# A graph network's attention pass: block sums kept in PSUM and copied out by ScalarE, masks of four steps at once on VectorE, transposed masks on ScalarE

## The edit

Two PSUM banks become one tensor of 1024 columns. Steps of one block of nodes accumulate in one bank (`start=False`), blocks with edges alternate between the banks, and after each step ScalarE copies the running sum to `acc`. A product with one column into column 508, with `start=True`, lets the other bank begin anew; it is issued in every step. The bank's column for each step is computed in the setup and read into registers on TensorE, VectorE and ScalarE. VectorE rescales the running sum in PSUM, once a batch. VectorE makes the masks of four steps in one operation (128x512). The transposed masks of four steps, which GpSimd made in one operation (L1124), are made by ScalarE in two (square of the distance, then one minus it, not below zero). The addition of the edge product is split in two, k first, v second, and the dot products wait for the first alone. The factors' product has a place in another bank (`pe_q[1]`), and a place in the order one step earlier. The edge weights of the first pass share memory with `q`. The core of the diff:

```diff
+    q = sb("q", [P, B * D])
+    weight = k["weight"] = q[:, 0:S]
...
+                e.tensor_copy(rank[:], quads[:, 4, :]).then_inc(ranked, 1)
+                e.wait_ge(ranked, 1)
+                e.tensor_scalar(rank[:], rank[:], 1, None, ALU.bitwise_and).then_inc(ranked, 1)
+                e.wait_ge(ranked, 2)
+                e.tensor_scalar(bank_row, rank[:], 512.0, None, ALU.mult)
...
-        mask = ph.sb("mask", [P, R, P])
-        apart = ph.sb("apart", [P, 2, P])
+        mask = ph.sb("mask", [P, 2 * QUAD, P])
+        apart = ph.sb("apart", [P, QUAD * P])
+        nought = ph.sb("nought", [1, P], BF16)
...
-        sums = [ph.psum("sum0"), ph.psum("sum1")]
+        sums = ph.stack.enter_context(nc.psum_tensor(f"{name}_sums", [P, 1024], F32))
...
-        factor = [bank[:, 3 * P:3 * P + H] for bank in sums]
+        factor = pe_q[1][:, D:D + H]
...
-                def pick_rows(c):
-                    e.wait_ge(spots_got[c // 2 % 2], 16 * (c // 4 + 1))
-                    if c >= 2:
-                        e.wait_ge(q_done, (c - 1) * QUAD)
-                    e.tensor_scalar(pick[:, c % 2, :], spots[:, c // 2 % 2, c % 2 * QUAD * P:(c % 2 + 1) * QUAD * P],
-                                    k["own"][:, 0:1], None, ALU.is_equal).then_inc(picked, 1)
...
-                    if i % QUAD == 2:
-                        pick_rows(i // QUAD)
...
+                def factors(i):
+                    n = i - LAG - 1
+                    if 0 < n < T and n % BATCH == 0:
+                        j = n // BATCH
+                        e.wait_ge(masked, n // QUAD + 1)
+                        e.wait_ge(drop_set, j)
+                        e.wait_ge(dots_done, min(i - 1, T))
+                        e.matmul(factor, mask[0:1, n % (2 * QUAD), :], scale[0:1, j % 2, :],
+                                 start=True, stop=True).then_inc(factor_done, 1)
...
+                def clear(at):
+                    e.matmul(sums[:, bass.ds(at + 508, 1)], nought[0:1, :], nought[0:1, 0:1], start=True, stop=True)
                 def sum_up(n):
-                    j = n // BATCH
-                    e.wait_ge(masked, n + 1)
-                    if n >= 2:
-                        e.wait_ge(added, n - 1)
-                    if n % BATCH == 0 and j:
-                        e.wait_ge(drop_set, j)
-                        e.matmul(factor[n % 2], mask[0:1, n % R, :], scale[0:1, j % 2, :], start=True, stop=True).then_inc(factor_done, 1)
+                    nonlocal bank
+                    if n == 0:
+                        e.wait_ge(nought_set, 1)
+                        clear(0)
+                        clear(512)
+                    else:
+                        e.wait_ge(taken, n)
+                        clear(512 - bank)
+                    bank = banks.at(n)
+                    e.wait_ge(masked, n // QUAD + 1)
                     e.wait_ge(weighed, n + 1)
-                    e.matmul(sums[n % 2][:, 0:VALS], mask[:, n % R, :], vals[:, n % R, :],
-                             start=True, stop=True).then_inc(summed, 1)
+                    if n % BATCH == 0 and n:
+                        e.wait_ge(rescaled, n // BATCH)
+                    e.matmul(sums[:, bass.ds(bank, VALS)], mask[:, n % (2 * QUAD), :], vals[:, n % R, :],
+                             start=False, stop=True, skip_group_check=True).then_inc(summed, 1)
...
+                    factors(i + 1)
...
+                def take_factors(i):
+                    n = i - LAG - 1
+                    if 0 < n < T and n % BATCH == 0:
+                        e.wait_ge(factor_done, n // BATCH)
+                        e.tensor_scalar(rescale[:], factor, 1.0, None, ALU.add).then_inc(factor_set, 1)
...
+                    e.tensor_tensor(kvj[:, i % 2, :, 0:C], kv[:, i % NG, 0:D].rearrange("p (h c) -> p h c", h=H),
+                                    pe_e[i % 2][:, 0:D].rearrange("p (h c) -> p h c", h=H), ALU.add).then_inc(kj_done, 1)
                     if i >= NV:
                         e.wait_ge(weighed, i - NV + 1)
-                    ka, va = i % 2, 2 + i % NV
-                    by_head_kv = "p t (h c) -> p t h c"
-                    e.tensor_tensor(kvj[:, ka:va + 1:va - ka, :, 0:C],
-                                    kv[:, i % NG, :].rearrange("p (t d) -> p t d", t=2).rearrange(by_head_kv, h=H),
-                                    pe_e[i % 2][:, 0:D].unsqueeze(1).to_broadcast([P, 2, D]).rearrange(by_head_kv, h=H),
-                                    ALU.add).then_inc(kvj_done, 1)
-                    e.wait_ge(kvj_done, i + 1)
+                    e.tensor_tensor(kvj[:, 2 + i % NV, :, 0:C], kv[:, i % NG, D:].rearrange("p (h c) -> p h c", h=H),
+                                    pe_e[i % 2][:, 0:D].rearrange("p (h c) -> p h c", h=H), ALU.add).then_inc(vj_done, 1)
+                    e.wait_ge(kj_done, i + 1)
                     e.wait_ge(q_done, i + 1)
+                    take_factors(i)
...
+                def make_masks(c):
+                    if c >= 2:
+                        e.wait_ge(summed, (c - 1) * QUAD)
+                    at = c % 2 * QUAD
+                    e.tensor_tensor(mask[:, at:at + QUAD, :], k["iota"][:].unsqueeze(1).to_broadcast([P, QUAD, P]),
+                                    k["local"][:, c * QUAD:(c + 1) * QUAD].unsqueeze(2).to_broadcast([P, QUAD, P]),
+                                    ALU.is_equal).then_inc(masked, 1)
+                def rescale_sums(n):
                     j = n // BATCH
-                    if n % BATCH == 0 and j:
-                        e.wait_ge(scale_done, j + 1)
-                        e.tensor_scalar(scale[:, j % 2, :], scale[:, j % 2, :], -1.0, None, ALU.add).then_inc(drop_set, 1)
-                def add_sums(n):
-                    j = n // BATCH
-                    rows = acc[:, bass.ds(where.at(n), VALS)]
-                    if n:
-                        e.wait_ge(added, n)
-                    e.wait_ge(summed, n + 1)
-                    if n % BATCH == 0 and j:
-                        e.tensor_scalar(rescale[:], factor[n % 2], 1.0, None, ALU.add).then_inc(factor_set, 1)
-                        e.wait_ge(factor_set, j)
-                        by_node = rows.rearrange("p (h c) -> p h c", h=H)
-                        e.tensor_tensor(by_node, by_node, rescale[:].unsqueeze(2).to_broadcast([P, H, HV]),
-                                        ALU.mult).then_inc(rescaled, 1)
-                        e.wait_ge(rescaled, j)
-                    e.tensor_tensor(rows, rows, sums[n % 2][:, 0:VALS], ALU.add).then_inc(added, 1)
+                    by_node = sums[:, bass.ds(banks.only(n - 1), VALS)].rearrange("p (h c) -> p h c", h=H)
+                    e.wait_ge(factor_set, j)
+                    e.wait_ge(taken, n)
+                    e.tensor_tensor(by_node, by_node, rescale[:].unsqueeze(2).to_broadcast([P, H, HV]),
+                                    ALU.mult).then_inc(rescaled, 1)
                 for i in range(END):
                     if i < T:
                         logits(i)
-                    if 0 <= i - LAG - 2 < T:
-                        add_sums(i - LAG - 2)
...
-                    if 0 <= i - LAG < T:
-                        drop_less_one(i - LAG)
+                    n = i - LAG + 1
+                    if 0 <= n < T and n % QUAD == 0:
+                        make_masks(n // QUAD)
+                    if 0 < n < T and n % BATCH == 0:
+                        drop_less_one(n // BATCH)
...
+                def how_far(c):
+                    at = c % 2 * QUAD * P
+                    e.wait_ge(spots_got[c // 2 % 2], 16 * (c // 4 + 1))
+                    if c:
+                        e.wait_ge(picked, c)
+                    e.activation(apart[:], spots[:, c // 2 % 2, at:at + QUAD * P], ACT.Square,
+                                 bias=k["own"][:, 0:1], scale=-1.0).then_inc(apart_done, 1)
+                def pick_rows(c):
+                    e.wait_ge(apart_done, c + 1)
+                    if c >= 2:
+                        e.wait_ge(q_done, (c - 1) * QUAD)
+                    e.activation(pick[:, c % 2, :], apart[:], ACT.Relu, bias=k["one"][:, 0:1], scale=-1.0).then_inc(picked, 1)
...
-                        e.activation(apart[:, n % 2, :], k["iota"][:], ACT.Square, bias=k["local"][:, n:n + 1],
-                                     scale=-1.0).then_inc(apart_done, 1)
-                        e.wait_ge(apart_done, n + 1)
-                        if n >= R:
-                            e.wait_ge(summed, n - R + 1)
-                        e.activation(mask[:, n % R, :], apart[:, n % 2, :], ACT.Relu, bias=k["one"][:, 0:1],
-                                     scale=-1.0).then_inc(masked, 1)
...
+                def take(n):
+                    rows, bank = acc[:, bass.ds(where.at(n), VALS)], sums[:, bass.ds(banks.at(n), VALS)]
+                    e.wait_ge(summed, n + 1)
+                    if n:
+                        e.wait_ge(taken, n)
```

(148 more changed lines are left out.)

## The computation

```python
q = (x @ Wq + bq).reshape(n, H, C)
k = (x @ Wk + bk).reshape(n, H, C)
v = (x @ Wv + bv).reshape(n, H, C)
e = (edge_attr @ We).reshape(-1, H, C)
kj = k[src] + e
vj = v[src] + e
logits = jnp.einsum('ehc,ehc->eh', q[dst], kj) / np.sqrt(C)
m = jax.ops.segment_max(logits, dst, num_segments=n)
ex = jnp.exp(logits - m[dst])
denom = jax.ops.segment_sum(ex, dst, num_segments=n)
a = ex / (denom[dst] + 1e-16)
agg = jax.ops.segment_sum(vj * a[:, :, None], dst, num_segments=n)
return agg.reshape(n, H * C) + x @ Ws + bs
```

## Where the time went without the edit

| | before |
|---|---|
| median of three runs, us | 5192.31 |
| the three runs, us | 5187.81, 5192.69, 5192.31 |
| the profiled execution, us: time, span | 5195.71, 5193.9 |
| busy share of the span: TensorE, its weight loads, VectorE, ScalarE, GpSimd | 83%, 63%, 81%, 57%, 60% |
| mean granted clock of TensorE, share of full speed | 0.931 |
| data moved by DMA | 924.14 MB, 178 GB/s |

### Its profile

How to read it: one execution, slowest core, us unless ns; L and a number is a source line. 1 busy time by engine, 2 the same in 40 slices (tenths; PEclk the granted TensorE clock), 3 DMA queues, 4 the chain that set the end, 5 groups by cost and what they waited for, 6 DMA issues and landing times. The chain is left out here.

```text
span 5193.9 us, 109571 instructions
## 1 busy us (share of the span) xinstructions
PE 4310.1 (83%) x17898; PEld 3284.3 (63%) x17898; DVE 4215.4 (81%) x21717; ACT 2963.0 (57%) x10810; POOL 3103.2 (60%) x2997
## 2 busy tenths in 40 slices
PE   2666666679899999999999988899999999999980
PEld 1444444445577777777777764577777777777750
DVE  5555555568799999999999976799999999999978
ACT  0000000013188887888888882188888888888881
POOL 5777777710466666666666640566666666666630
PEclk9888777789999999999999988999999999999985
DMA  2444444435677767777777744677766777777744
GB/s 68 118 118 118 118 117 118 117 100 170 189 215 207 206 204 206 209 206 215 207 207 205 211 146 137 206 211 209 211 207 206 211 208 211 204 208 211 212 123 149
DMA packets 587857, 924.14 MB, mean 178 GB/s; under 512 B 95202, under 2 KB 414696, under 8 KB 587189
## 3 DMA queue, kind: packets, MB, share of 16 engines
q0 software_dynamic: 171408, 540.40, 36.1%
q1 hardware_dynamic: 415782, 376.74, 24.1%
HBM read 845.44 MB, written 71.34 MB: 177 GB/s over the span
## 5 line engine op out<-in xcount | busy, mean ns | idle before, releaser
L1134 POOL DMA_INDIRECT e_kv<-kv,src x1664 | 1621.2, 974 | 688.1 <-issue 321.6
L1380 ACT ACTIVATE e_vals<-e_kvj,e_ex 128x65 f32<-128x65 f32 x6656 | 1750.3, 334 | 0.0
L1195 PE MATMUL e_sum<-e_vals,e_mask 128*128 128x260 f32 x3328 | 1076.2, 406 | 202.9 <-ACT e_vals L1380 202.5
L1239 DVE TENSOR_TENSOR e_kvj<-e_kv,e_e 128x512 f32<-128x512 f32 x1664 | 1123.6, 675 | 72.1 <-DMA e_kv<-kv,src 31.9
L1249 DVE CUSTOM_DVE_ANT_0 e_kvj<-e_kvj,e_q 128x64 f32<-128x64 f32 x6656 | 1075.3, 217 | 65.6 <-PE e_q L1156 5.0
L1146 PE MATMUL e_e<-e_we,e_ea 112*128 112x256 f32 x3328 | 1008.3, 384 | 32.0 <-DMA e_ea<-attr_tiles 15.7
L1156 PE MATMUL e_q<-q,e_pick 128*128 x3328 | 1001.4, 382 | 32.4 <-POOL e_pick L1124 31.6
L1147 PE MATMUL e_e<-e_we,e_ea 112*128 112x256 f32 x3328 | 991.4, 379 | 0.0
L1124 POOL TENSOR_SCALAR e_pick<-e_spots,own 128x512 f32<-128x512 bf16 x416 | 658.4, 1583 | 443.8 <-DMA e_spots<-locals 436.0
L488 PE MATMUL e_sum<-e_x,e_mask 128*128 x1664 | 584.5, 498 | 400.1 <-DMA e_x<-x_rows,e_src 283.2
L466 POOL DMA_INDIRECT e_x<-x_rows,e_src x783 | 743.0, 949 | 265.4 <-issue 172.8
(11 more groups left out here) (204 smaller groups left out, 3144.5 us busy)
## 6 DMA issues: line engine op xcount, KB each, us to landing
e_ea<-attr_tiles SPq DMA_DIRECT2D x1664, 112.0 KB
e_spots<-locals SPq DMA_DIRECT2D x208, 256.0 KB
e_kv<-kv,src POOLq DMA_INDIRECT x1664
kv<-n_proj_rows SPq DMA_DIRECT2D x98, 256.0 KB
n_x<-x_rows SPq DMA_DIRECT2D x98, 128.0 KB
e_block_cols<-cols SPq DMA_DIRECT2D x98, 128.0 KB
skip<-e_block_rows SPq DMA_DIRECT2D x98, 128.0 KB
n_skip<-skip SPq DMA_DIRECT2D x98, 128.0 KB, 2.2
```

The source lines that it names most:

```text
L1134: e.indirect_dma_start(out=kv[:, u, :], out_offset=None, **rows_of(kv_rows, k["src"][:, i:i + 1])).then_inc(kv_got[u], 16)
L1195: e.matmul(sums[n % 2][:, 0:VALS], mask[:, n % R, :], vals[:, n % R, :], start=True, stop=True).then_inc(summed, 1)
L1239: e.tensor_tensor(kvj[:, ka:va + 1:va - ka, :, 0:C], kv[:, i % NG, :].rearrange("p (t d) -> p t d", t=2).rearrange(by_head_kv, h=H), pe_e[ ...
L1380: by_weight = e.activation(vals[:, n % R, h * HV:(h + 1) * HV], kvj[:, 2 + n % NV, h, :], ACT.Copy, scale=ex[:, b % 2, h, r:r + 1])
```

## Measured

New time over old: 1.138, so slower.

The changed kernel took 5914.94 us (median of 8 runs, 5892.51 to 5925.24) against 5192.5 us (8 runs). The ratio is 1.138, 95% interval 1.1365 to 1.1402: slower by 722 us, where about 60 us less was forecast. The profiled execution's span is 5925.4 us.

What follows compares the result with a forecast made beforehand. TensorE and VectorE, both nearly full and waiting for each other, were taken to bound the edge passes. TensorE's 1.87 + 0.13 us plus 0.02 empty makes 2.02 us, 0.04 less; 1664 steps save about 60 us: 5130 us, range 4990 to 5270.

Steps and rivals of the forecast that it cites:

- That TensorE is nearly full in these passes and sets the pace in plain steps: Attention edge passes: TensorE busy 375.9 of 400 us; in plain steps four products back to back, about 1.74 us a step.
- That VectorE would save 85 ns a step: VectorE, edge passes: additions dropped and split, masks made once in four steps, -85 ns a step, more where independent operations overlap.
- That TensorE has 1.87 us of work a step and 0.19 us empty: TensorE before the change, edge passes: estimated 1.87 us of work a step, about 0.19 us empty, partly for ScalarE's values.
- That the relief pays with TensorE's empty time: Edge passes: VectorE's relief shortens only TensorE's empty time; if 0.02 us stays, a step takes 2.02 us, 0.04 less.
- That moving GpSimd's masks to ScalarE is level, as ScalarE had 69 of 400 us free: ScalarE, edge passes: swaps two masks a step for one copy and two wide operations in four steps, and stays level.
- The forecast's sum: TensorE's step in the edge passes: 1.87 + 0.13 = 2.00 us of work, 2.02 us if 0.02 us stays empty.
- That the clearing product costs 0.13 us a step: TensorE, edge passes: the one-column product ahead of each sum adds 0.13 us, raising work to 2.00 us a step.
- The strongest way to the slow side: Edge passes: clearing waits for ScalarE's copy, held at exponentials by VectorE's maxima; 2.12 us a step, about 5290 us; slower 0.30.

## Review

### Why the prediction was wrong

**The main cause.** The change made the kernel 722 us slower by two things in the two attention passes. First, the transposed masks moved to ScalarE, which runs its operations in the order of the program. ScalarE now waits for the 256 KB loads of positions, its copy of the sums stands behind that wait, and TensorE waits for the copy (24.3 of 400 us). Behind the longest of these waits its granted clock was at half for some microseconds. With the loads issued four steps earlier alone the kernel took 5507.09 us instead of 5914.94: 408 us. With the transposed masks back on GpSimd alone it took 5524.34 us. Second, each step got a one-column product that clears the other bank. With early loads and without that product the kernel took 5175.18 us: another 332 us. The split depends on the order, as each cause hides a part of the other: without the clearing product alone the kernel took 5732.33 us (183 us less), and early loads then gave the other 557 us.

Point by point:

- *That TensorE is nearly full in these passes and sets the pace in plain steps.* Right: one product every 0.43 us, 1.74 us a step, and each added piece of TensorE work moved the time once the waits were gone.
- *That VectorE would save 85 ns a step.* Right in direction and mis-sized. Without the two causes it was busy 327 us in 195 steps instead of 372 in 194, 0.24 us a step less, as an addition that follows an independent one starts before that one has ended (the value addition began 0.34 us after the key addition, though each lasts 0.41 us, and the dot products 0.33 us after the value addition).
- *That TensorE has 1.87 us of work a step and 0.19 us empty.* Not settled. By busy time it is 1.94 and 0.12 us (375.90 of 400 us, 194 steps), but a product counts as busy for 0.60 us where the next can start after 0.43, so short gaps hide in it.
- *That the relief pays with TensorE's empty time.* Hardly: with both causes out, the kernel took 5175.18 us against 5189.14, 14 us less, though the two had the same products. By busy time TensorE was then still empty 0.10 us a step (381.22 of 400 us busy, 195 steps). New waits, such as that for the rescaling in PSUM (7.6 of 400 us), stand there; whether they are the reason was not tested.
- *That moving GpSimd's masks to ScalarE is level, as ScalarE had 69 of 400 us free.* This is the step that failed most. The busy time did stay level (2963 us before, 2925 after). But the move was judged by busy time and not by what the operation waits for. The profile before had it in one line: GpSimd waited 53.0 of 400 us for these loads. That wait was harmless there, as GpSimd works ahead of those who use its masks: TensorE waited for them 0.4 us. The forecast's sum had no term for this wait on ScalarE, where it cost 408 us.
- *That the clearing product costs 0.13 us a step.* Mis-sized: 0.30 us in undisturbed steps, of which 0.20 us a step (332 us in 1664 steps) showed in the time. The forecast took the distance from a one-row product to the sum (0.13 us), and left out what stood around it in the same timeline of the kernel before:

```profile
2211.91 0.60 PE L1156 MATMUL e_q<-q,e_pick 128*128 x2
2212.44 0.22 PE L1174 MATMUL e_back<-ident,e_out_f 1*128 1x1 f32 x1
2212.52 0.20 PE L1175 MATMUL e_back<-ident,e_out_b 1*128 1x1 f32 x1
2212.65 0.71 PE L1195 MATMUL e_sum<-e_vals,e_mask 128*128 128x260 f32 x2
2213.19 0.60 PE L1146 MATMUL e_e<-e_we,e_ea 112*128 112x256 f32 x2
```

The first of the two one-row products began 0.53 us after the query and not 0.43, and the edge product 0.54 us after the sum and not 0.43. Each switch to a one-row product and back costs about 0.10 us, besides the product. With 128 rows in the clearing the extra time ahead of it went away (0.44 us behind the query), and with early loads the kernel took 5364.01 us, 143 us less than with one row.
- *The strongest way to the slow side* named the right link, TensorE's wait for ScalarE's copy, but the wrong cause of it, the exponentials. ScalarE waited for VectorE before the exponentials 48.7 us of 400 in the kernel before, and 0.5 us after. Its price, 5290 us, was far too small.

The Trainium skill, "TensorE: Matmul & The Clock Gate", section "Step-by-step: what each phase is for", says that the engine pulls weight loads ahead of running products if the row groups don't conflict or the load goes to the background weights, and that the number of rows does not change the time of a load. The second agrees (93 ns for 1 row, 96 for 128). The first agrees for loads of 112 and 128 rows alone: a load of 128 rows for the clearing product began 0.22 us after the start of the product before it, a load of one row 0.52 us after, though products follow each other at 0.43.

### What to carry to other kernels

Before an operation moves to another engine, read what it waits for, and what stands behind it in the new engine's queue: a wait that an engine working ahead takes for free can stop the chain elsewhere, and an earlier load is then the first thing to try. When the cost of a small product is taken from a timeline, measure from the last start of the undisturbed stream ahead of it to the first start behind it. And remove two suspected causes together as well as alone: here either one hid part of what the other was worth (183 us alone, 332 us with the other gone).

### What the runs showed of the hardware

- Weights of one row did not load while a product of 128 rows streamed (the load began 0.52 us after that product's start); weights of 128 rows did (0.22 us after). With the one the one-column product cost 0.30 us a step, with the other 0.12 us.
- After TensorE had been idle for 2.28 us and then partly idle for 0.63 us more, its granted clock was at half (0.66 in a window of 10 us, products 0.85 us apart instead of 0.43). With the loads of positions issued four steps earlier it was 1.00 over 400 us. The clock's own share of the 408 us was not measured apart.
